# Attention messages split into two single-pass parts for the sparse sums on TensorE

## The chip, the core and the metric

The kernel runs on one core of one Trainium2 chip. What is measured is the device time of the whole program in microseconds (us). The program is a stack of four graph layers and four expert layers over 3125 nodes and 50,000 edges; this case touches only the first graph layer, an attention layer.

## What is computed

The attention layer of the reference, for each of four heads:

```python
z = h @ W[hd].T
e = leaky_relu((z @ a_src)[edge_src] + (z @ a_dst)[edge_dst], 0.01)
ex = exp(e - segment_max(e, edge_dst)[edge_dst])
den = segment_sum(ex, edge_dst)
alpha = ex / maximum(den[edge_dst], 1e-09)
out = segment_sum(alpha[:, None] * z[edge_src], edge_dst)
```

The kernel leaves the subtraction of the maximum out, sums `ex * z[edge_src]` (256 columns) and `ex` (4 columns) per destination node together, and divides at the end. All of it is float32.

## The kernel before

`edge_attention` (phase `att`) takes the destinations of the first 384 nodes (which have most edges, since the edges are sorted by destination and are dense there) as dense products: `dense_load` and `dense_exps` on ACT, `dense_weights` on DVE (L1711, L1714), `dense_sums` on PE (L1540). The rest of the edges are taken sparsely, in chunks of 4 x 125 edges. A group is four chunks, k = 0 to 3. There are 17 groups, so 68 chunks; the dense work is spread over the first 13 groups, one block behind chunk 0 and one behind chunk 2 of a group. A chunk's destinations lie in one window of 128 nodes, or in two; there are 90 pairs of chunk and window.

Every engine runs its own stream in program order, and semaphores tie the streams:

- **SP** loads the chunk's source indices and destination rows. **POOL** gathers the source rows into `got` with four indirect DMAs per chunk (L1485); the buffer of chunk c is free for chunk c + 4 once DVE has made its messages.
- **DVE**, in the turn of chunk c: `compare_rows` of chunk c + 2 (L1691, one for each window), `score` of chunk c + 1 (L1699 to L1705; it waits for PE's look-up), then the messages `msg` of chunk c (L1732, which waits for ACT's exponents), then for each window the one-hot matrix `hot` (L1739). The second window of a chunk uses the same buffer of `hot`, so it waits until PE has finished the first window's products. After chunks 0 and 2 `dense_weights` follows, which waits for ACT's exponents.
- **ACT**, in the turn of chunk c: `exponent` of chunk c + 1 (L1606), then for each window the copy of the sums from PSUM into `acc` (L1634, the eviction), then `dense_exps` (four activations, L1618 and L1619), ahead of them `dense_load` after chunks 0 and 2.
- **PE**, in the turn of chunk c: `look_up` of chunk c + 2 (L1506, L1511), then `gather_sums` of chunk c: for each window four products of `hot` (125x128, the weights) with `msg` (125x260, moving, L1524), and a closing product that adds the old `acc` (L1527), after which ACT evicts. After chunks 1 and 3 come the `dense_sums`.

A float32 product stands in the trace as two weight loads and two matmuls. Two later layers (L1056) already multiply operands of type fp32r, which stand there as one weight load and one matmul; their split is made by L1296, L1298 and L1299 on DVE.

Of the kernel before, what the change touches and what calls it, by code (L numbers as in the profile page):

```python
# [5 lines left out]
ALU = mybir.AluOpType  # L6
ACT = mybir.ActivationFunctionType
AX = mybir.AxisListType.X
F32 = mybir.dt.float32
I32 = mybir.dt.int32  # L10

N = 3125
P = 128
# [5 lines left out]
D = 256  # L19
H = D // 128  # L20
EDGES = 50000
HEADS = 4
HD = D // HEADS
# [430 lines left out]
EP = 125  # L454
# [863 lines left out]
CH = 4  # L1318
NCH = ETILES // CH
EC = CH * EP  # L1320
FW = HEADS * (HD + 1)
# [8 lines left out]
def edge_attention(K):  # L1330
    nc = K.nc
    BF16, FP16 = mybir.dt.bfloat16, mybir.dt.float16
    V = 2 * HEADS
    DN = DENSE * P
    HF = HD + 1
    with Phase(nc, "att") as ph:
# [4 lines left out]
        mine = ph.sb("mine", [P, T])  # L1341
        left = ph.sb("left", [P, T, V])
        table = ph.sb("table", [P, T, V, 3], BF16)
        zero = ph.sb("zero", [P, 512], BF16)
        rows = ph.sb("rows", [P, 4, EC], FP16)
        index = ph.sb("index", [EP, 4, CH], I32)
        got = ph.sb("got", [EP, 4, CH, FW])
        msg = ph.sb("msg", [EP, 4, CH, FW])
        hotT = ph.sb("hotT", [P, 2, EC], BF16)
        hot = ph.sb("hot", [EP, 4, CH, P])  # L1350
        bme = ph.sb("bme", [EP, 2, CH * V])
        sa, sb_, sm = (ph.sb(n, [EP, 4, CH, HEADS]) for n in ("sa", "sb", "sm"))

# [11 lines left out]
        ag = [ph.ps(f"ag{k}") for k in range(4)]  # L1365
        dn = [ph.ps(f"dn{i}") for i in range(2)]
        numbered, tabled, zeroed, x_in, stored, tick, passed = (ph.sem(n) for n in ("numbered", "tabled", "zeroed", "x_in", "stored", "tick", "passed"))
# [3 lines left out]
        hotT_made, hotT_used, summed, scored, exp_made, msg_made = (  # L1371
            ph.sem(n) for n in ("hotT_made", "hotT_used", "summed", "scored", "exp_made", "msg_made"))
        hot_made, hot_used, agged, evicted, all_in, step, closing, x_made = (
            ph.sem(n) for n in ("hot_made", "hot_used", "agged", "evicted", "all_in", "step", "closing", "x_made"))
        spread, shifted, lowered, ones_made, dense_in = (ph.sem(n) for n in ("spread", "shifted", "lowered", "ones_made", "dense_in"))
        block_in = [ph.sem(f"block_in{i}") for i in range(2)]
        dense_exp, dense_max, dense_w, dense_used = ([ph.sem(f"{n}{i}") for i in range(2)] for n in ("dense_exp", "dense_max", "dense_w", "dense_used"))
# [49 lines left out]
        with nc.Block() as block:  # L1427
# [61 lines left out]
            def _(e):  # L1489
# [3 lines left out]
                for v in range(2):  # L1493
                    for h in range(HEADS):
                        if v:
                            e.wait_ge(shifted, h + 1)
                        for w in range(DENSE):
                            ins = e.transpose(ag[h][:, w * P:(w + 1) * P], K.bm[:, v, h, w:w + 1].broadcast_to([P, P]), K.ident[:])
# [15 lines left out]
                    windows(e, of_chunk, pair)  # L1514

                def gather_sums(c, k, of_chunk):
                    e.wait_ge(msg_made, c + 4)
                    e.sem_inc(passed, 1)

                    def pair(w, p, again):  # L1520
                        e.wait_ge(hot_made, p + 1)
                        e.wait_ge(evicted, p + 1 + 3 * again)
                        for i in range(CH):
                            ins = e.matmul(ag[k][:, 0:FW], hot[:, k, i, :], msg[:, k, i, :], start=i == 0, stop=False)  # L1524
                        ins.then_inc(hot_used, 1)
                        e.wait_ge(evicted, p + 4)
                        e.matmul(ag[k][:, 0:FW], K.ident[:], acc[:, bass.ds(w, 1), :].rearrange("p a f -> p (a f)"), start=False, stop=True).then_inc(agged, 1)  # L1527
                    windows(e, of_chunk, pair)
# [52 lines left out]
                for p, of in enumerate(PAIRS):  # L1581
# [3 lines left out]
                    for n, t in enumerate(of):  # L1585
                        for h in range(H):
                            ins = e.transpose(xT_ps[:, (n * H + h) * P:(n * H + h + 1) * P], acc[:, t, h * 128:(h + 1) * 128], K.ident[0:P, 0:P])
# [6 lines left out]
            def _(e):  # L1594
# [8 lines left out]

                def exponent(c, k):
                    e.wait_ge(scored, c + 1)
                    e.activation(msg[:, k, :, D:FW], sm[:, k, :, :], ACT.Exp).then_inc(exp_made, 1)  # L1606

                def dense_load(t, i, n):

# [14 lines left out]
                def body(r, dense, final):  # L1624
                    word = window_words(e, r, first_g)
                    for k in range(4):
                        c = 4 * r + k
                        if not (final and k == 3):
                            exponent(c + 1, (k + 1) % 4)
                        of_chunk = word(k)  # L1630

                        def pair(w, p, again):
                            e.wait_ge(agged, p + 1)
                            e.copy(acc[:, bass.ds(w, 1), :].rearrange("p a f -> p (a f)"), ag[k][:, 0:FW]).then_inc(evicted, 1)  # L1634
                        windows(e, of_chunk, pair)
                        if dense == "both" and k < 2:
                            if k == 0:
                                dense_load(2 * r - 1, 0, r - 1)
                            dense_exps(2 * r - 1, 0, (2 * k, 2 * k + 1))
                        if dense and k >= 2:  # L1640
                            if k == 2:
                                dense_load(2 * r, 1, r)
                            dense_exps(2 * r, 1, (2 * k - 4, 2 * k - 3))
                        if final and k == 3:
                            e.wait_ge(evicted, of_chunk[1] + of_chunk[2] + 4)
                            e.sem_inc(all_in, 1)
# [22 lines left out]
            def _(e):  # L1669
# [52 lines left out]
                def body(r, dense, final):  # L1722
                    word = window_words(e, r, first_g)
                    for k in range(4):
                        c = 4 * r + k
                        if not (final and k >= 2):
                            compare_rows(k + 2, r + (k + 2) // 4, word(k + 2))
                        if not (final and k == 3):
                            score(c + 1, (k + 1) % 4, r + (k + 1) // 4, word(k + 1))
                        of_chunk = word(k)  # L1730
                        e.wait_ge(exp_made, c + 1)
                        e.tensor_tensor(msg[:, k, :, 0:D].rearrange("p c (h f) -> p c h f", h=HEADS), got[:, k, :, 0:D].rearrange("p c (h f) -> p c h f", h=HEADS),  # L1732
                                        msg[:, k, :, D:FW].rearrange("p c (h a) -> p c h a", a=1).broadcast_to([EP, CH, HEADS, HD]), ALU.mult).then_inc(msg_made, 1)
                        own = column(K.dst_col, r, first_g, k).rearrange("p (c a) -> p c a", a=1).broadcast_to([EP, CH, P])

                        def pair(w, p, again):

                            e.wait_ge(hot_used, p + 1 + 3 * again)
                            e.tensor_tensor(hot[:, k, :, :], nodes[:, bass.ds(w * P, P)].rearrange("p (a n) -> p a n", a=1).broadcast_to([EP, CH, P]), own, ALU.is_equal).then_inc(hot_made, 1)  # L1739
                        windows(e, of_chunk, pair)  # L1740
                        if dense == "both" and k == 0:
                            dense_weights(1, r)
                        if dense == "both" and k == 2:
                            dense_weights(0, r)
# [813 lines left out]
```

## Time and profile before

| | |
|---|---|
| median of three runs | 3979.9 us (3979.58 to 3987.86) |
| the profiled execution, its own time | 3982.68 us |
| its span in the trace | 3980.9 us |
| busy over the span: PE, DVE, ACT, POOL | 2940.1, 2075.6, 1085.5, 925.1 us |
| phase `att`, chunk loop | about 925 to 1475 us of the span |
| of it with dense work / without | 925 to 1372 (52 chunks) / 1372 to 1475 (16 chunks) |

The program is a sequence of phases with a barrier between them, so a phase's length adds to the whole directly. Inside the loop an engine's busy time is the time of its instructions; what it waits for is listed by the instruction that it waits at and by what ended the wait. "issue" is idle time in which the engine waited for nothing that the profile shows, such as its own register and branch instructions.

### The profile page before, as it was taken

The page shows a single profiled execution, that of the slowest core. Times are in us where ns is not written, and L with a number is a line of the kernel's source. Part 1 is how long each engine was busy: PE and PEld are TensorE (multiplying, and loading weights), DVE is VectorE, ACT ScalarE, POOL GpSimd, SP SyncE. Part 2 cuts the span into 40 slices and gives each one's busy share as a digit, 9 for nine tenths or more (in the row PEclk, how much of TensorE's full clock was granted, in tenths as well). Part 3 has the DMA queues.
Part 4 walks back from the last instruction along what each step waited for, and adds up shares of the span by engine and source line. Part 5 has one row for each costly group of instructions (what it writes and reads, how often), then busy time and mean ns, then how long its engine had stood idle before and what let it go on. Part 6 is the DMA issues. An engine that isn't in the chain of part 4 may idle for free. (4 is left out here: it accounts for less than half of the span.)

```text
span 3980.9 us, 61040 instructions
## 1 busy us (share of the span) xinstructions
PE 2940.1 (74%) x15652; PEld 2353.9 (59%) x15653; DVE 2075.6 (52%) x4349; ACT 1085.5 (27%) x2483; POOL 925.1 (23%) x704
## 2 busy tenths in 40 slices
PE   3366666535777766994699789996886995797895
PEld 2133333324666646992355689995785883596784
DVE  5799999984655555446533521114266223435322
ACT  1033344432333211331232223332431222242221
POOL 0000000007776640330000023331000662000463
PEclk9798777766888776998899799998886997897998
DMA  2432333334443326652555466662963773685676
GB/s 76 166 112 93 110 132 132 132 116 124 105 104 90 88 71 228 185 151 74 208 174 163 183 180 182 184 175 83 327 229 126 188 190 100 218 289 190 160 189 192
DMA packets 358348, 619.12 MB, mean 156 GB/s; under 512 B 68052, under 2 KB 287640, under 8 KB 340600
## 3 DMA queue, kind: packets, MB, share of 16 engines
q1 hardware_dynamic: 268184, 521.04, 38.9%
q0 software_dynamic: 73216, 88.13, 11.9%
q10 hardware_dynamic: 16800, 8.20, 0.9%
q8 instruction: 67, 1.10, 0.1%
q14 instruction: 81, 0.66, 0.1%
HBM read 452.64 MB, written 167.39 MB: 156 GB/s over the span
## 5 line engine op out<-in xcount | busy, mean ns | idle before, releaser
L2400 ACT ACTIVATE blk_hidT<-blk_h,blk_w 128x128 f32<-128x128 f32 x1152 | 328.4, 368 | 865.0 <-PE blk_h L2358 865.0
L2358 PE MATMUL blk_h<-blk_xT,blk_w 128*128 128x128 f32 x4608 | 555.7, 278 | 0.0
L2358 PEld LDWEIGHTS blk_h<-blk_xT,blk_w 128*128 128x128 f32 x4608 | 538.2, 194 | 0.9
L2368 PE MATMUL blk_y<-ffn_w,blk_hidT 128*128 x2304 | 530.2, 380 | 0.0
L2322 POOL DMA_INDIRECT blk_xg<-xn,gidx x200 | 196.0, 980 | 1364.5 <-POOLq L68 1187.5
L771 PE MATMUL cnt_acc<-cnt_hot_cell,cnt_hot_src 125*128 x1216 | 302.1, 407 | 249.5 <-DVE cnt_hot_cell L878 248.3
L2433 DVE TENSOR_TENSOR blk_y<-blk_y,ffn_b 128x256 f32<-128x256 f32 x200 | 84.9, 425 | 718.7 <-PE blk_y L2368 711.1
L2368 PEld LDWEIGHTS blk_y<-ffn_w,blk_hidT 128*128 128x128 f32 x2304 | 423.5, 191 | 49.1 <-issue 0.7
L2333 POOL DMA_INDIRECT xres<-blk_y,sidx x200 | 316.9, 1585 | 581.9 <-DVE blk_y L2436 397.9
L1485 POOL DMA_INDIRECT att_got<-feat,att_index x272 | 389.3, 1431 | 158.2 <-issue 84.0
L771 PEld LDWEIGHTS cnt_acc<-cnt_hot_cell,cnt_hot_src 125*128 x1216 | 136.0, 112 | 409.1 <-issue 366.5
L855 DVE CUSTOM_DVE_ANT_0 cnt_junk<-cnt_a_row,cnt_gone 128x3200 bf16<-128x3200 f32 x100 | 347.7, 3484 | 17.3 <-ACT cnt_gone L796 11.3
L1524 PE MATMUL att_ag<-att_msg,att_hot 125*128 125x260 f32 x720 | 249.3, 506 | 104.9 <-DVE att_hot L1739 56.7
L1056 PE MATMUL agg_p<-agg_counts,agg_upper 128*128 128x416 f32 (+1 forms) x800 | 284.3, 355 | 47.3 <-ACT agg_counts L1157 36.5
L1076 PE MATMUL agg_p<-agg_wgt,agg_feat 128*128 128x384 f32 (+1 forms) x800 | 272.5, 505 | 17.1 <-DVE agg_wgt L1291 14.9
L1056 PE MATMUL agg_p<-agg_counts,agg_lower 128*128 128x416 f32 (+1 forms) x800 | 282.3, 353 | 0.0
L1524 PEld LDWEIGHTS att_ag<-att_msg,att_hot 125*128 125x128 f32 x720 | 171.3, 250 | 152.5 <-issue 88.0
L878 DVE TENSOR_SCALAR cnt_hot_cell<-cnt_cells,cnt_offset,edges_key 125x800 f16 x608 | 254.7, 481 | 0.0
L1076 PEld LDWEIGHTS agg_p<-agg_wgt,agg_feat 128*128 128x128 f32 x800 | 153.7, 192 | 135.2 <-issue 41.9
L823 ACT COPY cnt_strip<-cnt_acc 128x400 f32<-128x400 f32 x200 | 88.7, 495 | 506.3 <-PE cnt_acc L776 506.3
L1157 ACT CAST agg_counts<-agg_block 128x1664 fp32r<-128x1664 f32 (+1 forms) x100 | 151.0, 1535 | 227.9 <-PE agg_p L1056 130.4
L1056 PEld LDWEIGHTS agg_p<-agg_counts,agg_upper 128*128 128x128 f32 x800 | 156.3, 195 | 52.1 <-issue 39.8
(399 smaller groups left out, 3855.0 us busy)
## 6 DMA issues: line engine op xcount, KB each, us to landing
blk_w<-in_L_w1b SPq DMA_DIRECT2D x88, 1028.0 KB
blk_w<-in_L_w1b SPq DMA_DIRECT2D x112, 514.0 KB
agg_block<-adj SPq DMA_DIRECT2D x50, 832.0 KB
adj<-cnt_strip SPq DMA_DIRECT2D x25, 1600.0 KB, 7.1
adjT<-cnt_counts SPq DMA_DIRECT2D x25, 1600.0 KB, 10.5
agg_block<-adj SPq DMA_DIRECT2D x50, 768.0 KB
agg_block<-adjT SPq DMA_DIRECT2D x25, 832.0 KB, 4.4
agg_feat<-feat SPq DMA_DIRECT2D x150, 128.0 KB, 4.3
```

What stands on the lines that cost most here:

```text
L771: ins = e.matmul(acc[i % 2][h][:, 0:HALF], hot_src[:, at, n, :].rearrange("p a d -> p (a d)"), hot_cell[:, at, n, h * HALF:(h + 1) * HALF] ...
L855: e.tensor_tensor_reduce(junk[:, h % 2, :], a_row[:, h, :], gone[:], 1.0, -FAR, ALU.subtract, ALU.max, top_j[:, k, h:h + 1]).then_inc(top_ ...
L878: ins = e.tensor_scalar(hot_cell[:, into, n, :].rearrange("p a d -> p (a d)"), cells[:], offset[:, bass.ds(w, 1)], K.key[:, bass.ds(t + n, ...
L1056: ins = e.matmul(ps[4 * i + c][0:M, 0:n], part_[:, s, i * M:(i + 1) * M], counts[:, s, c0:c0 + n], start=isinstance(t, int) and t == 0 and ...
L1076: ins = e.matmul(ps[4 * i + c][0:M, 0:n], feat[:, k, i * M:(i + 1) * M], rhs, start=isinstance(t, int) and t == 0, stop=isinstance(t, int) ...
L1485: e.indirect_dma_start(got[:, k, i, :], None, K.feat, bass.IndirectOffsetOnAxis(ap=index[:, k, i:i + 1], axis=0)).then_inc(gathered[k], 16)
L1524: ins = e.matmul(ag[k][:, 0:FW], hot[:, k, i, :], msg[:, k, i, :], start=i == 0, stop=False)
L2322: e.indirect_dma_start(xg[:, b % B4, :], None, K.xn, bass.IndirectOffsetOnAxis(ap=K.gidx[:, b:b + 1], axis=0)).then_inc(gathered[b % B4], 16)
L2333: e.indirect_dma_start(K.xres, bass.IndirectOffsetOnAxis(ap=K.sidx[:, b:b + 1], axis=0), y[:, b % B4, :], None, bounds_check=bound, oob_is ...
L2358: ins = e.matmul(h_ps[s][c // 4][:, (c % 4) * 128:(c % 4 + 1) * 128], w1[:, s4, h * F + c * 128:h * F + (c + 1) * 128], xT[:, s, h, :], st ...
L2368: ins = e.matmul(y_ps[s][:, 0:D], hidT[:, s, c, :], w2[:, bass.ds(x_, 1), c, :].rearrange("p a f -> p (a f)"), start=c == 0, stop=c == FC - 1)
L2400: e.activation(hidT[:, s, c, :], h_ps[s][c // 4][:, (c % 4) * 128:(c % 4 + 1) * 128], func, bias=w1[:, s4, H * F + c:H * F + c + 1]).then_ ...
```

## The change

`msg` is no longer multiplied as float32. For each chunk DVE cuts it with a bit mask (the low 12 of the 32 bits are cleared) into `top12`, and subtracts that from `msg` to get `lower`; ACT copies `top12` into `upper`. `upper`, `lower` and `hot` have the type fp32r. PE multiplies `hot` with `upper` and with `lower` and adds both into the same sums. The buffers of `msg` go from four to two, and `top12`, `upper` and `lower` have two each. Three semaphores are new: `topped` (DVE to DVE and to ACT), `halved` (DVE to PE) and `raised` (ACT to PE). The closing product stays float32.

```diff
-        msg = ph.sb("msg", [EP, 4, CH, FW])
+        msg = ph.sb("msg", [EP, 2, CH, FW])
+        top12 = ph.sb("top12", [EP, 2, CH, FW])
+        upper, lower = ph.sb("upper", [EP, 2, CH, FW], F32R), ph.sb("lower", [EP, 2, CH, FW], F32R)
-        hot = ph.sb("hot", [EP, 4, CH, P])
+        hot = ph.sb("hot", [EP, 4, CH, P], F32R)
...
                 def gather_sums(c, k, of_chunk):
-                    e.wait_ge(msg_made, c + 4)
+                    e.wait_ge(halved, c + 1)
+                    e.wait_ge(raised, c + 1)
...
                         for i in range(CH):
-                            ins = e.matmul(ag[k][:, 0:FW], hot[:, k, i, :], msg[:, k, i, :], start=i == 0, stop=False)
+                            for part in (upper, lower):
+                                ins = e.matmul(ag[k][:, 0:FW], hot[:, k, i, :], part[:, k % 2, i, :], start=i == 0 and part is upper, stop=False)
...
                             exponent(c + 1, (k + 1) % 4)
+                        e.wait_ge(topped, c + 1)
+                        e.sem_inc(passed, 1)
+                        e.copy(upper[:, k % 2, :, :], top12[:, k % 2, :, :]).then_inc(raised, 1)
                         of_chunk = word(k)
...
+                        e.wait_ge(msg_made, c + 4)
+                        e.tensor_scalar(top12[:, k % 2, :, :].bitcast(I32), msg[:, k % 2, :, :].bitcast(I32), -4096, None, ALU.bitwise_and).then_inc(topped, 1)
+                        e.wait_ge(topped, c + 1)
+                        e.tensor_tensor(lower[:, k % 2, :, :], msg[:, k % 2, :, :], top12[:, k % 2, :, :], ALU.subtract).then_inc(halved, 1)
```

On DVE, the turn of the first chunk before the change; `edges_win_i` is the table from which an engine loads the chunk's windows:

```order
L1705 TENSOR_TENSOR att_sm<-att_sa,att_sb 125x16
L1401 TENSOR_LOAD edges_win_i
L1401 ISA x2
L1732 TENSOR_TENSOR att_msg<-att_got,att_msg 125x4x256
L1408 UNCONDITIONAL_BRANCH
L1408 ISA
L1738 REGISTER_ALU
L1739 REGISTER_ALU
L1739 ISA
L1739 TENSOR_TENSOR att_hot<-att_nodes,edges_dst_col 125x512
```

The same place after the change:

```order
L1714 TENSOR_TENSOR att_sm<-att_sa,att_sb 125x16
L1405 TENSOR_LOAD edges_win_i
L1405 ISA x2
L1741 TENSOR_TENSOR att_msg<-att_got,att_msg 125x4x256
L1744 TENSOR_SCALAR att_top<-att_msg 125x1040
L1746 TENSOR_TENSOR att_lower<-att_msg,att_top 125x1040
L1412 UNCONDITIONAL_BRANCH
L1412 ISA
L1751 REGISTER_ALU
L1752 REGISTER_ALU
L1752 ISA
L1752 TENSOR_TENSOR att_hot<-att_nodes,edges_dst_col 125x512
```

The mask and the subtraction now stand between the messages and the one-hot matrix of every chunk.

On ACT, the same turn before the change (two `exponent`s stand together there, of chunks 0 and 1):

```order
L1606 ACTIVATE att_msg<-att_sm 125x4x4 x2
L1401 ISA
L1401 TENSOR_LOAD edges_win_i
L1401 ISA x2
L1408 UNCONDITIONAL_BRANCH
L1408 ISA
L1634 REGISTER_ALU
L1634 ISA
L1634 COPY att_acc<-att_ag 128x260
```

And after it:

```order
L1612 ACTIVATE att_msg<-att_sm 125x4x4 x2
L1638 CAST att_upper<-att_top 125x1040
L1405 ISA
L1405 TENSOR_LOAD edges_win_i
L1405 ISA x2
L1412 UNCONDITIONAL_BRANCH
L1412 ISA
L1643 REGISTER_ALU
L1643 ISA
L1643 COPY att_acc<-att_ag 128x260
```

The copy into `upper` stands behind the next chunk's exponent and ahead of this chunk's eviction, so also behind the dense exponents of the chunk before.

## Rows read from the trace of the kernel before

**Rows 1.** Windows view, chunk loop and its stretch without dense work.

```profile
core 0: us, PE busy (x) PEld busy (x) DVE busy (x) ACT busy (x) POOL busy (x), PEclk, DMA share, GB/s
925.00:1475.00 550.00, 407.47 (x1919) 335.75 (x1918) 302.03 (x565) 147.72 (x358) 379.68 (x265) 0.82 0.41 94
1372.00:1475.00 103.00, 76.24 (x313) 59.14 (x311) 46.32 (x107) 11.75 (x38) 58.24 (x46) 0.85 0.30 72
```

**Rows 2.** Groups, 925 to 1475: count, busy us, mean ns, idle before and releasers.

```profile
L1485 POOL DMA_INDIRECT att_got<-feat,att_index x265 | 380.6, 1436 | 146.4 <-DVE att_msg L1732 74.2 <-issue 72.2
L1524 PE MATMUL att_ag<-att_msg,att_hot 125*128 125x260 f32 x720 | 249.3, 506 | 104.9 <-DVE att_hot L1739 56.7 <-issue 28.3 <-ACT att_acc L1634 17.8
L1732 DVE TENSOR_TENSOR att_msg<-att_got,att_msg 125x1024 f32<-125x1024 f32 x68 | 83.1, 1222 | 21.1 <-ACT att_msg L1606 13.5 <-issue 7.6
```

**Rows 3.** Waits of DVE, 925 to 1475: us in total, times, longest.

```profile
DVE att_hot L1739 <- PE att_ag L1524: 87.0, 22, 5.8
DVE att_hotT L1691 <- issue: 48.2, 61, 1.5
DVE att_high_e L1711 <- ACT att_low_e L1619: 34.4, 16, 7.7
DVE att_bme L1699 <- issue: 33.1, 57, 1.2
DVE att_msg L1732 <- ACT att_msg L1606: 13.5, 9, 3.2
DVE att_sa L1702 <- DMA att_got<-feat,att_index: 8.7, 4, 2.7
```

**Rows 4.** Line L1296 and other single-input DVE work, and L1299: groups as above.

```profile
L1296 DVE TENSOR_SCALAR agg_top<-agg_feat 128x256 int32<-128x256 int32 x100 | 29.2, 292 | 207.2 <-PE agg_p L1056 143.3 <-DMA agg_feat<-feat 63.4 <-DVE agg_rstd L1216 0.4
L543 DVE CAST rng_val<-rng_raw 100x500 f32<-100x500 int32 x2 | 0.8, 418 | 18.2 <-DMA rng_raw<-in_dst 18.2
L1299 DVE TENSOR_TENSOR agg_lower<-agg_feat,agg_top 128x256 fp32r<-128x256 f32 x100 | 41.8, 418 | 0.0
```

**Rows 5.** Timeline, one dense turn: start us, us, engine, line.

```profile
1142.31 0.68 DVE L1739 TENSOR_TENSOR att_hot<-att_nodes,edges_dst_col 125x512 f32 x1
1143.23 3.23 PE L1524 MATMUL att_ag<-att_msg,att_hot 125*128 125x260 f32 x8 [1.54 <-DVE att_hot L1739]
...
1147.53 0.38 ACT L1634 COPY att_acc<-att_ag 128x260 f32 x1 [5.13 <-PE att_ag L1527]
...
1147.90 0.71 DVE L1739 TENSOR_TENSOR att_hot<-att_nodes,edges_dst_col 125x512 f32 x1
...
1149.42 0.60 ACT L1619 ACTIVATE att_low_e<-att_shift,att_a_low 128x384 f32<-128x384 f32 x1
...
1150.16 1.76 DVE L1711 TENSOR_TENSOR att_high_e<-att_high_e,att_low_e 128x1536 f32<-128x1536 f32 x1 [1.55 <-ACT att_low_e L1619]
1152.03 1.76 DVE L1714 SCALAR_TENSOR_TENSOR att_high_e<-att_high_e,att_block 128x1536 f32<-128x1536 f32 x1
```

**Rows 6.** Timeline, one window's products, at a low and at a high clock.

```profile
1120.83 3.10 PEld L1524 LDWEIGHTS att_ag<-att_msg,att_hot 125*128 125x128 f32 x8 [1.76 <-issue]
1120.84 3.83 PE L1524 MATMUL att_ag<-att_msg,att_hot 125*128 125x260 f32 x8 [1.68 <-issue]
...
1373.59 1.61 PEld L1524 LDWEIGHTS att_ag<-att_msg,att_hot 125*128 125x128 f32 x8 [0.39 <-issue]
1373.60 2.01 PE L1524 MATMUL att_ag<-att_msg,att_hot 125*128 125x260 f32 x8 [0.31 <-issue]
```

**Rows 7.** Line L1056, fp32r products of two later layers: duration ns min/median/max.

```profile
L1056 PEld LDWEIGHTS agg_p<-agg_counts,agg_lower x800: 187/188/334, 2798.0 to 3613.6; 128*128 128x128 f32 x160
L1056 PE MATMUL agg_p<-agg_counts,agg_lower x800: 333/351/549, 2798.3 to 3613.8; 128*128 128x416 f32 x80, 128*128 128x384 f32 x80
```

**Rows 8.** Line L1157, ACT copies from f32 into fp32r: groups as above.

```profile
L1157 ACT CAST agg_counts<-agg_block 128x1664 fp32r<-128x1664 f32 x50 | 78.6, 1587 | 145.0 <-DMA agg_feat<-feat 97.5 <-PE agg_p L1056 47.6
L1157 ACT CAST agg_counts<-agg_block 128x1536 fp32r<-128x1536 f32 x50 | 72.4, 1483 | 82.8 <-PE agg_p L1056 82.8
```

More of the change, by code:

```diff
@@ L1332, in edge_attention @@
     BF16, FP16 = mybir.dt.bfloat16, mybir.dt.float16
+    F32R = mybir.dt.float32r
     V = 2 * HEADS
@@ L1374, in edge_attention @@
             ph.sem(n) for n in ("hot_made", "hot_used", "agged", "evicted", "all_in", "step", "closing", "x_made"))
+        topped, halved, raised = ph.sem("topped"), ph.sem("halved"), ph.sem("raised")
         spread, shifted, lowered, ones_made, dense_in = (ph.sem(n) for n in ("spread", "shifted", "lowered", "ones_made", "dense_in"))
@@ L1605, in exponent @@
                     e.wait_ge(scored, c + 1)
-                    e.activation(msg[:, k, :, D:FW], sm[:, k, :, :], ACT.Exp).then_inc(exp_made, 1)
+                    e.activation(msg[:, k % 2, :, D:FW], sm[:, k, :, :], ACT.Exp).then_inc(exp_made, 1)
                 def dense_load(t, i, n):
@@ L1731, in body @@
                         e.wait_ge(exp_made, c + 1)
-                        e.tensor_tensor(msg[:, k, :, 0:D].rearrange("p c (h f) -> p c h f", h=HEADS), got[:, k, :, 0:D].rearrange("p c (h f) -> p c h f", h=HEADS),
-                                        msg[:, k, :, D:FW].rearrange("p c (h a) -> p c h a", a=1).broadcast_to([EP, CH, HEADS, HD]), ALU.mult).then_inc(msg_made, 1)
+                        e.tensor_tensor(msg[:, k % 2, :, 0:D].rearrange("p c (h f) -> p c h f", h=HEADS), got[:, k, :, 0:D].rearrange("p c (h f) -> p c h f", h=HEADS),
+                                        msg[:, k % 2, :, D:FW].rearrange("p c (h a) -> p c h a", a=1).broadcast_to([EP, CH, HEADS, HD]), ALU.mult).then_inc(msg_made, 1)
+                        e.wait_ge(msg_made, c + 4)
+                        e.tensor_scalar(top12[:, k % 2, :, :].bitcast(I32), msg[:, k % 2, :, :].bitcast(I32), -4096, None, ALU.bitwise_and).then_inc(topped, 1)
+                        e.wait_ge(topped, c + 1)
+                        e.tensor_tensor(lower[:, k % 2, :, :], msg[:, k % 2, :, :], top12[:, k % 2, :, :], ALU.subtract).then_inc(halved, 1)
                         own = column(K.dst_col, r, first_g, k).rearrange("p (c a) -> p c a", a=1).broadcast_to([EP, CH, P])
```

## Prediction

> **What bounds the kernel now.** The change touches one phase, so I read the windows view of its chunk loop first. The loop takes 550 us, in which PE is busy for 407, POOL for 380, DVE for 302 and ACT for 148 [rows 1]. By busy time PE would be the one to relieve. But a busy share says nothing of who waits for whom, so I read the groups and then DVE's own waits. PE's products (L1524) have 104.9 us of idle time ahead of them, 56.7 of it until DVE has made `hot`; POOL's gathers have 146.4, 74.2 of it until DVE has made the messages [rows 2]. So both wait for DVE. DVE in turn has about 248 us without work (550 less 302), and they fall into three kinds [rows 3]. Some 81 us (48.2 + 33.1) are "issue", its own register and branch instructions between the windows, which nobody can fill for it. Then 87 us stand before the 22 one-hot matrices of a second window, about 4 us each: DVE waits until PE has done the first window, PE could not start that window before DVE made its one-hot, so this is a handoff in a chain, not slack. Only the rest is real waiting for others that run beside it: 34.4 us for ACT's dense exponents, 13.5 for the small exponents, 8.7 for gathered rows. The loop's chain thus runs through DVE nearly all the time, with short handoffs to PE and ACT. Whatever is put into DVE's stream lengthens the loop, apart from what those 57 us (34.4 + 13.5 + 8.7) can swallow.
>
> **What PE gives back.** The number of weight loads and matmuls stays 720 each: two fp32r products take the place of one float32 product that stood as two passes. What can change is the time of a pass. At the high clock the eight weight loads of a window take 1.61 us and the last matmul ends at 2.01; at the low clock 3.10 and 3.83 [rows 6]. That is a pace of about 0.20 us a pass, (1.61 - 0.19) / 7, and 0.39 at the low clock, (3.10 - 0.34) / 7, with 0.19 and 0.34 for one load. The fp32r products of the later layers have weight loads of 0.188 us, at most 0.334 [rows 7], and these have to be made here too. So a pass can't come closer than 0.19 or 0.33 behind the last, and a window's eight passes save 8 x 0.01 = 0.1 us, or 8 x 0.06 = 0.5 us at the low clock. The last matmul is shorter as well, by 0.1 to 0.2 us. I take 0.2 us for a window at the high clock and 0.7 at the low one. For most of the 90 windows this hides, because PE then waits for DVE the longer. It counts where DVE waits for PE, in the 22 second windows: 4 to 15 us. The granted clock is 0.82 on average [rows 1], nearer to the high level, and longer pauses of PE can only lower it, so I take 0.4 us each, **9 us** saved.
>
> **What DVE gets.** Two instructions for each of the 68 chunks, over 1040 elements in a lane.
> - The mask. A mask over 256 elements of int32 takes 292 ns (L1296), and a cast over 500 takes 418 [rows 4], which makes 0.52 ns an element; 418 + 540 x 0.52 = 0.70 us. From above it is bounded by the two-input work, 1.24 us (next item). I take 0.70, since both rows are of the same kind of instruction.
> - The subtraction. The messages' multiplication over 1024 elements takes 1.222 us [rows 2]; 16 more elements give 1.24. That the result is fp32r costs nothing: over 256 elements it is 418 ns (L1299) [rows 4].
> - Two waits of DVE on itself (`msg_made`, `topped`). The chained pair in the dense work shows the price: L1711 ends at 1150.16 + 1.76 = 1151.92, L1714 starts at 1152.03 [rows 5], so 0.11 us each.
>
> That is 0.70 + 1.24 + 0.22 = 2.16 us a chunk, and 68 x 2.16 = **147 us**. Queued behind them are the chunk's `hot`, the next `compare_rows` and `score`, thus all that PE, ACT and POOL wait for. The fp32r type of `hot` adds nothing by the same row as above.
>
> **What swallows some of it.** The 34.4 us before L1711 are a race between DVE and the chain PE, eviction, dense exponents. In the sample, `hot` of one chunk ends at 1142.99 and ACT's exponents end at 1150.02, 7.0 us later; DVE was there at 1148.61 and waited 1.55 [rows 5]. With 2.16 us more on DVE it comes at 7.8 and would not wait. But ACT gets work as well (next item), so I take half, **17 us** (0 to 34). Of the 22.2 us for small exponents and rows I likewise take half, **11 us** (0 to 22).
>
> **What ACT gets.** One copy of 1040 elements a chunk. The casts of 1664 and 1536 take 1587 and 1483 ns [rows 8], 0.81 ns an element, so 1.08 us; 68 of them are 73 us, beside 148 busy in 550. As busy time it is hidden. As a place in the order it is not free: it stands behind the dense exponents of the chunk before, and PE's products now wait for it. In the sample ACT is done 7.0 us after the last `hot`, an exponent of 0.2 and the copy follow, so `upper` is ready after 8.3 us; the next `hot` on DVE is ready after 5.6 + 2.16 = 7.8. PE then starts about 0.5 us late. Where dense work lies between, DVE is over 3.5 us later and nothing is late. DVE feels PE's lateness in the second windows only: at 0.5 us in half of 22, **6 us** (0 to 20; the low clock gives more).
>
> **POOL** waits 74 us for DVE now and has 550 - 380 - 72 of room [rows 2]; with a longer loop it waits more. By the Trainium skill (SBUF — State Buffer, section Who interferes with whom) a DVE instruction in a two-port mode, as a masked tensor_scalar can be, locks descriptor work on GpSimd out for its whole length. That would make the gathers longer by at most the mask itself; 68 x 0.7 = 48 us more for POOL, an estimate, still leave it below the loop's new length.
>
> **The sum.** 147 - 9 - 17 - 11 + 6 = **116 us** on a profiled execution of 3982.7. The median of the runs is 3979.9, and the difference of 3 us is of the runs, not of the change, so I add to the median: **4096 us**. With every credit in full it is 147 - 15 - 34 - 22 = 76, so 4056. With the mask at 1.24 us (68 x 0.54 = 37 more), no credits but the 9, and 20 for late copies it is 195, so 4175.
>
> **Rivals.**
> - *PE paces the loop.* Then DVE's 147 us fit into its idle 248, and each of 90 windows shrinks by 0.2 to 0.7 us: 18 to 63 us, say 40, so 3940. For it speaks PE's busy time of 407; the low DVE share too. Against it: PE waits 56.7 us for `hot`, and 81 us of DVE's idle time are its own issue. It decides the other way once less than 9 us of DVE's 147 stay in the chain. The Trainium skill (Perfetto Trace Analysis, section Identifying the Most-Contended Engine) says to relieve the engine with the highest occupancy, TensorE judged by its weight loads. Here that order is POOL, PE's loads, DVE, and the waits put it the other way round. Chance 4%.
> - *DVE's work is hidden just so far that both sides cancel.* It needs about 138 us of cover, and 57 are there; 3972 to 3988. Chance 3%.
> - *The copy on ACT closes a ring.* `upper` waits for the dense exponents, PE for `upper`, the eviction for PE, the exponents for the eviction. In the sample one such turn would be 8.3 us and DVE's own 7.8, so they lie close. If both lengthen each other, the 34 us are not swallowed, and late starts cost 1 us in each of 52 chunks: 147 - 9 + 52 - 11 = about 180, so 4160. Chance 10%.
> - *The products don't get cheaper*, or fp32r passes are as long as float32 ones: 9 us more, 4105, within the range.
>
> **How the numbers follow.** The forecast, DVE's stream lengthens the loop and a part is swallowed, has 83%. I set the range to 4048 to 4150: the low end is the sum with all credits and a little, the high one takes the dearer mask or half of the ring. Outside 0.2% (8 us, about what a measurement can tell from no change): faster 4%, same 3%, slower 93%.
>
> **What would show it.** The loop, 550 us before, should take about 665. The mask should show 0.70 us, the subtraction 1.24, DVE busy about 434 in the loop. PE's wait for DVE and POOL's for the messages should grow, DVE's wait for the dense exponents shrink; the 22 second windows should wait 3.5 us or so. A wait of PE for ACT's copy above some 20 us would speak for the ring. I am wrong if the loop shortens, if DVE shows new idle time where its queue is full, or if time moves in other phases, which the change doesn't touch.

## The result, and the profile after

The changed kernel takes 4069.75 us (median of 4 runs, 4065.91 to 4072.36), the kernel before 3981.08 (median of 4). The ratio is 1.0219, with an interval of 1.0201 to 1.0236: slower by 89 us. The forecast was 4096 with a range of 4048 to 4150.

Nearly all of it lies in the chunk loop. Its end, the first copy of the dense sums into `acc`, moved from 1474.48 to 1562.27 us of the span, by 87.8 (first the line before the change, then the one after it):

```profile
1474.48 0.56 DVE L1750 COPY att_acc<-att_dn 128x384 f32<-128x384 f32 x1 [3.45 <-ACTq L1646]
```

```profile
1562.27 0.56 DVE L1763 COPY att_acc<-att_dn 128x384 f32<-128x384 f32 x1 [4.36 <-ACTq L1655]
```

What follows takes 2506 us in the trace of before and 2508 after. The windows view of the loop, which answers to [rows 1] with the same columns:

```profile
925.00:1562.00 637.00, 416.36 (x1915) 369.49 (x1915) 429.87 (x698) 215.99 (x425) 412.76 (x264) 0.57 0.34 81
```

DVE's busy time rises by 128 us (302 to 430), its idle time falls by 41 (248 to 207). Two other columns move. POOL is busy for 33 us longer, for which the forecast had set 48 as the most. TensorE's granted clock falls from 0.82 to 0.57, which is near the lower of its two levels, 1.2 of 2.4 GHz; the forecast had a fall, without a size.

The groups of the loop that answer to [rows 2] (line, engine, operation; count; busy us, mean ns; idle time ahead and what ended it):

```profile
L1489 POOL DMA_INDIRECT att_got<-feat,att_index x264 | 413.4, 1566 | 192.6 <-DVE att_msg L1741 122.9 <-issue 69.8
L1530 PE MATMUL att_ag<-att_upper,att_hot 125*128 125x260 f32 x360 | 162.2, 452 | 197.4 <-DVE att_hot L1752 111.2 <-ACT att_upper L1638 65.2 <-ACT att_acc L1643 14.0
...
L1746 DVE TENSOR_TENSOR att_lower<-att_msg,att_top 125x1040 fp32r<-125x1040 f32 x68 | 84.5, 1243 | 2.3
L1741 DVE TENSOR_TENSOR att_msg<-att_got,att_msg 125x1024 f32<-125x1024 f32 x68 | 83.1, 1222 | 9.7 <-issue 6.9 <-ACT att_msg L1612 2.8
L1638 ACT CAST att_upper<-att_top 125x1040 fp32r<-125x1040 f32 x68 | 71.4, 1050 | 29.2 <-DVE att_top L1744 29.0
...
L1744 DVE TENSOR_SCALAR att_top<-att_msg 125x1040 int32<-125x1040 int32 x68 | 47.8, 703 | 2.3
```

The new instructions have the predicted sizes: mask 0.703 us (0.70 said), subtraction 1.243 (1.24), ACT's copy 1.05 (1.08). The idle time ahead of mask and subtraction is 2.3 us each for 68 chunks, 0.03 us a wait.

DVE's waits in the loop, which answer to [rows 3]:

```profile
DVE att_hot L1752 <- PE att_ag L1530: 79.0, 22, 7.6
DVE att_hotT L1700 <- issue: 52.9, 63, 1.5
DVE att_bme L1708 <- issue: 33.5, 57, 1.2
DVE att_msg L1741 <- issue: 6.9, 12, 0.6
DVE att_high_e L1720 <- ACT att_low_e L1625: 6.5, 2, 6.3
DVE att_sa L1711 <- DMA att_got<-feat,att_index: 4.1, 2, 2.5
DVE att_bme L1708 <- PE att_lk L1515: 3.3, 8, 0.4
DVE att_msg L1741 <- ACT att_msg L1612: 2.8, 5, 0.6
```

The wait for the dense exponents went from 34.4 to 6.5, for the small ones from 13.5 to 2.8, for rows from 8.7 to 4.1: 43 of the 57 us are swallowed. The 22 second windows wait 79.0, hardly less than the 87.0 before.

A timeline of two turns (start us, us, engine, line; PEld is a weight load) shows both new chains:

```profile
1202.25 1.22 DVE L1741 TENSOR_TENSOR att_msg<-att_got,att_msg 125x1024 f32<-125x1024 f32 x1
...
1203.51 0.70 DVE L1744 TENSOR_SCALAR att_top<-att_msg 125x1040 int32<-125x1040 int32 x1
...
1204.24 1.24 DVE L1746 TENSOR_TENSOR att_lower<-att_msg,att_top 125x1040 fp32r<-125x1040 f32 x1
...
1205.40 0.68 DVE L1752 TENSOR_TENSOR att_hot<-att_nodes,edges_dst_col 125x512 fp32r x1
...
1207.70 0.57 PE L1530 MATMUL att_ag<-att_upper,att_hot 125*128 125x260 f32 x1
1207.85 0.33 PEld L1530 LDWEIGHTS att_ag<-att_lower,att_hot 125*128 125x128 f32 x1
...
1208.06 0.42 PE L1530 MATMUL att_ag<-att_lower,att_hot 125*128 125x260 f32 x1
1208.07 0.33 PEld L1530 LDWEIGHTS att_ag<-att_upper,att_hot 125*128 125x128 f32 x1
...
1209.36 0.42 PE L1530 MATMUL att_ag<-att_lower,att_hot 125*128 125x260 f32 x1
...
1213.90 0.60 ACT L1625 ACTIVATE att_low_e<-att_shift,att_a_low 128x384 f32<-128x384 f32 x1
1214.08 0.68 DVE L1752 TENSOR_TENSOR att_hot<-att_nodes,edges_dst_col 125x512 fp32r x1
...
1214.51 1.04 ACT L1638 CAST att_upper<-att_top 125x1040 fp32r<-125x1040 f32 x1
...
1216.21 0.57 PE L1530 MATMUL att_ag<-att_upper,att_hot 125*128 125x260 f32 x1 [5.12 <-ACT att_upper L1638]
```

First the stream of DVE: from the messages' start to that of `hot` it takes 3.15 us. Before, it took 1.14: in the turn of [rows 5] the messages start at 1141.17 and `hot` at 1142.31.

```profile
1141.17 1.22 DVE L1732 TENSOR_TENSOR att_msg<-att_got,att_msg 125x1024 f32<-125x1024 f32 x1
```

That is 2.01 us more a chunk, and 68 of them are 137. Then the copy: in the next chunk `hot` is ready at 1214.76, but ACT, which had the dense exponents to finish, ends the copy at 1215.55, and PE starts at 1216.21. 17 times in the loop it was the copy that released PE last. The eight passes of the first window start at 1207.70 and end at 1209.78, 2.08 us at the low clock (granted 0.50 from 1207 to 1210), where eight float32 passes took 3.83 [rows 6].

### The profile page after: what moved, and what is told of

Same layout as the page of the kernel before. It is cut to its first block and busy times, and to the rows that moved or that the text cites. A ratio compares the mean times of both kernels' runs of the same rounds, so it can differ in the third digit from the quotient of the medians.

```text
span 4070.6 us, 61347 instructions
## 1 busy us (share of the span) xinstructions
PE 2937.8 (72%) x15652; PEld 2381.6 (59%) x15653; DVE 2204.2 (54%) x4485; ACT 1153.8 (28%) x2551; POOL 959.1 (24%) x704
## 5 line engine op out<-in xcount | busy, mean ns | idle before, releaser
L771 PE MATMUL cnt_acc<-cnt_hot_cell,cnt_hot_src 125*128 x1216 | 292.7, 396 | 261.9 <-DVE cnt_hot_cell L878 260.3
L1489 POOL DMA_INDIRECT att_got<-feat,att_index x272 | 423.4, 1556 | 204.4 <-DVE att_msg L1741 122.9
L1056 PE MATMUL agg_p<-agg_counts,agg_upper 128*128 128x416 f32 (+1 forms) x800 | 284.4, 356 | 47.3 <-ACT agg_counts L1157 37.2
L1530 PE MATMUL att_ag<-att_upper,att_hot 125*128 125x260 f32 x360 | 162.2, 452 | 197.4 <-DVE att_hot L1752 111.2
L1056 PE MATMUL agg_p<-agg_counts,agg_lower 128*128 128x416 f32 (+1 forms) x800 | 282.7, 353 | 0.0
L1530 PEld LDWEIGHTS att_ag<-att_upper,att_hot 125*128 125x128 f32 x360 | 113.9, 316 | 219.6 <-issue 189.8
L1157 ACT CAST agg_counts<-agg_block 128x1664 fp32r<-128x1664 f32 (+1 forms) x100 | 151.1, 1535 | 226.2 <-PE agg_p L1056 128.9
L1056 PEld LDWEIGHTS agg_p<-agg_counts,agg_upper 128*128 128x128 f32 x800 | 156.9, 196 | 51.9 <-issue 39.0
```

The costliest lines, as they stand in the source:

```text
L771: ins = e.matmul(acc[i % 2][h][:, 0:HALF], hot_src[:, at, n, :].rearrange("p a d -> p (a d)"), hot_cell[:, at, n, h * HALF:(h + 1) * HALF] ...
L1056: ins = e.matmul(ps[4 * i + c][0:M, 0:n], part_[:, s, i * M:(i + 1) * M], counts[:, s, c0:c0 + n], start=isinstance(t, int) and t == 0 and ...
L1489: e.indirect_dma_start(got[:, k, i, :], None, K.feat, bass.IndirectOffsetOnAxis(ap=index[:, k, i:i + 1], axis=0)).then_inc(gathered[k], 16)
L1530: ins = e.matmul(ag[k][:, 0:FW], hot[:, k, i, :], part[:, k % 2, i, :], start=i == 0 and part is upper, stop=False)
```

## The experiments

All times are medians; each ratio is to the kernel before on the same chip, whose own medians there were 3980.6 to 3983.5, so differences between rows below carry some 3 us. "Dense first" and "two buffers" are explained where they come.

| | float32 products, no split | fp32r products, no split | split work, float32 products | the change: split, fp32r |
|---|---|---|---|---|
| order as it is | 3981.1 | 3945.3 | 4133.4 | 4069.8 |
| dense first | 3962.2 | 3931.1 | 4090.3 | 4058.1 |
| dense first, two buffers | 3925.9 | 3910.0 | not run | 3983.5 |

### The two halves of the change apart

**The split work with float32 products.** Mask, subtraction, copy and all waits stay; PE multiplies the uncut messages.

```diff
-        hot = ph.sb("hot", [EP, 4, CH, P], F32R)
+        hot = ph.sb("hot", [EP, 4, CH, P])
...
-                            for part in (upper, lower):
-                                ins = e.matmul(ag[k][:, 0:FW], hot[:, k, i, :], part[:, k % 2, i, :], start=i == 0 and part is upper, stop=False)
+                            ins = e.matmul(ag[k][:, 0:FW], hot[:, k, i, :], msg[:, k % 2, i, :], start=i == 0, stop=False)
```

> The changed kernel with its mask, subtraction, copy and waits all kept, but PE multiplies the uncut float32 message, as in the kernel before, so only the added work is left. If DVE's longer stream sets the loop, it takes as long as the changed kernel (4070) or 4 to 15 us longer, since float32 passes are a little dearer: 4070 to 4085. If it is the fp32r products, with a granted clock of 0.57 in the loop against 0.82 before, that cost the time, it comes out near the kernel before plus a part, 4000 to 4050, and the clock in the loop returns to about 0.8. If PE paced the loop, float32 products would cost 18 to 63 us more than the changed kernel: 4090 to 4130.

4133.44 us, ratio 1.0376 (1.0356 to 1.0397): 64 us above the change, and above all three ranges expected. So the work alone costs 150 us (3983.5 on that chip), and the cheaper products give 64 of them back. Its waits in the loop:

```profile
DVE att_hot L1751 <- PE att_ag L1529: 134.4, 22, 9.9
PE att_ag L1529 <- ACT att_upper L1637: 109.2, 33, 5.4
```

With the slower products PE is released by the copy in 33 windows instead of 17, and the second windows wait 134 us.

**fp32r products without the split.** Messages and `hot` are made as fp32r, and each message is multiplied twice, so PE has as many loads and products as in the change, and DVE and ACT nothing more than before.

```diff
-        msg = ph.sb("msg", [EP, 4, CH, FW])
+        msg = ph.sb("msg", [EP, 2, CH, FW], F32R)
-        hot = ph.sb("hot", [EP, 4, CH, P])
+        hot = ph.sb("hot", [EP, 4, CH, P], F32R)
...
-                            ins = e.matmul(ag[k][:, 0:FW], hot[:, k, i, :], msg[:, k, i, :], start=i == 0, stop=False)
+                            for part in range(2):
+                                ins = e.matmul(ag[k][:, 0:FW], hot[:, k, i, :], msg[:, k % 2, i, :], start=i == 0 and part == 0, stop=False)
...
```

> The other half alone: messages and one-hot matrices are fp32r, PE multiplies the same message twice in place of upper and lower (so the sums hold each message twice), and there is no mask, subtraction, copy or new wait. If PE's passes are only a little cheaper and mostly hidden: 3965 to 3980. If PE paces the loop: 3920 to 3960. If the fp32r products themselves pull the clock down and that costs time (closing products 0.64 for 0.39, dense sums 5.2 for 2.9 us): above 3985.

3945.27 us, ratio 0.9906 (0.9889 to 0.9924): 38 us faster than before. That lies in the range expected for a PE that paces the loop, but DVE's waits say where it comes from. The loop by the windows view, its longest wait of DVE, the group of its products, and three windows' products in the timeline, two at the high clock and one at the low:

```profile
925.00:1434.00 509.00, 385.44 (x1915) 342.92 (x1915) 301.38 (x562) 147.36 (x356) 381.02 (x263) 0.62 0.43 100
```

```profile
DVE att_hot L1742 <- PE att_ag L1527: 61.1, 22, 4.2
```

```profile
L1527 PE MATMUL att_ag<-att_msg,att_hot 125*128 125x260 f32 x720 | 172.6, 410 | 101.8 <-DVE att_hot L1742 65.0 <-issue 20.9 <-ACT att_acc L1637 15.9
```

```profile
1342.60 1.22 PE L1527 MATMUL att_ag<-att_msg,att_hot 125*128 125x260 f32 x8 [1.36 <-issue]
...
1350.41 1.22 PE L1527 MATMUL att_ag<-att_msg,att_hot 125*128 125x260 f32 x8 [0.93 <-DVE att_hot L1742]
1354.11 2.09 PE L1527 MATMUL att_ag<-att_msg,att_hot 125*128 125x260 f32 x8 [0.86 <-DVE att_hot L1742]
```

Eight fp32r passes take 1.22 us at the high clock and 2.09 at the low one; float32 took 2.01 and 3.83 [rows 6]. At the same clock a window saves 0.79 or 1.74 us, where the forecast had 0.2 or 0.7. Over all 90 windows the products take 1.92 us in the mean (172.6 / 90) after 2.77 (249.3 / 90 [rows 2]), 0.85 less. If PE paced the loop, 90 such gains would make 77 us, and 38 came. The new mean lies near the 2.09 of the low level, the old one nearer to the 2.01 of the high level, so more windows run at the low level than before, and that takes back a part of the saving. The second windows wait 26 us less (87.0 to 61.1), and the wait for the dense exponents falls from 34.4 to 20.8. And the granted clock falls to 0.62 without any work added on DVE or ACT. With the added work alone (the run before this one) it was 0.71, with both, in the change, 0.57. That fall is no net loss here: at 0.62 this kernel is faster than the one before at 0.82.

### The copy behind the dense exponents, and the mask

**Dense exponents first.** On ACT the chunk's dense loads and exponents are written ahead of its evictions, so that ACT does them while PE multiplies, and the next copy does not queue behind them.

```diff
-                        windows(e, of_chunk, pair)
                         if dense == "both" and k < 2:
...
                             dense_exps(2 * r, 1, (2 * k - 4, 2 * k - 3))
+                        windows(e, of_chunk, pair)
```

> The changed kernel with one thing moved: ACT does the dense loads and exponents of a turn ahead of its evictions instead of behind them, while it would wait for PE anyway. So the next copy into upper no longer stands behind them. PE's 65 us of waiting for the copy should go nearly to nothing. If those waits are hidden behind DVE but for the second windows: 4055 to 4068. If late copies cost about 1 us in every dense chunk: 4010 to 4030.

4058.12 us, ratio 1.0184 (1.0167 to 1.0201): 12 us faster than the change. PE's wait for the copy is nearly gone, and its wait for `hot` has taken the place:

```profile
PE att_ag L1530 <- DVE att_hot L1752: 159.8, 46, 7.7
...
DVE att_hot L1752 <- PE att_ag L1530: 69.7, 22, 5.0
...
PE att_ag L1530 <- ACT att_upper L1638: 4.2, 2, 2.3
```

**No mask.** DVE subtracts the message from itself, ACT copies the message: 0.70 us less DVE work a chunk, everything else as in the change.

```diff
-                        e.wait_ge(topped, c + 1)
+                        e.wait_ge(msg_made, c + 4)
...
-                        e.copy(upper[:, k % 2, :, :], top12[:, k % 2, :, :]).then_inc(raised, 1)
+                        e.copy(upper[:, k % 2, :, :], msg[:, k % 2, :, :]).then_inc(raised, 1)
...
-                        e.tensor_scalar(top12[:, k % 2, :, :].bitcast(I32), msg[:, k % 2, :, :].bitcast(I32), -4096, None, ALU.bitwise_and).then_inc(topped, 1)
-                        e.wait_ge(topped, c + 1)
-                        e.tensor_tensor(lower[:, k % 2, :, :], msg[:, k % 2, :, :], top12[:, k % 2, :, :], ALU.subtract).then_inc(halved, 1)
+                        e.tensor_tensor(lower[:, k % 2, :, :], msg[:, k % 2, :, :], msg[:, k % 2, :, :], ALU.subtract).then_inc(halved, 1)
```

> The changed kernel without the mask: ACT copies the uncut message into upper, and the subtraction takes the message from itself (so lower is zero and upper is the message as PE reads it). One DVE instruction of 0.70 us and its wait are gone in each of 68 chunks. If every microsecond on DVE counts in full: 68 x 0.73 = 50 us less, 4020. If part of it is given back as waits (those that the added work had swallowed, 43 us for 137): 4020 to 4040. If the copy on ACT or PE sets the pace, little is won: over 4050.

4059.02 us, ratio 1.0185 (1.0168 to 1.0202). DVE loses 68 x 0.73 = 50 us of stream (mask and its wait), and the time falls by 11. The rest turns into waits, those for the copy among them:

```profile
POOL att_got L1488 <- DVE att_msg L1740: 138.4, 33, 15.5
DVE att_hot L1749 <- PE att_ag L1529: 105.2, 22, 9.1
PE att_ag L1529 <- ACT att_upper L1637: 101.4, 24, 5.3
```

So one relief alone shows little: DVE's stream and the copy's chain are nearly equally long in the change, and each sets the end when the other is shortened.

**Both at once**, the edits of the last two together.

> The changed kernel without the mask (lower is zero, upper is the uncut message) and with ACT's dense work ahead of its evictions. Each alone gave 11 us. If DVE's stream and the copy behind the dense exponents are two chains of nearly the same length, each hides the other's relief, and together they give much more than 22: about 40 to 65 us less than the changed kernel, 4005 to 4030. If the two reliefs simply add: 4047. If something third (PE at a low clock in the second windows) holds the loop: over 4040.

4011.97 us, ratio 1.0081 (1.0066 to 1.0096): 58 us faster than the change, where the two alone gave 11 and 12. Against dense first alone it is 46, close to the 50 us of the mask. With the copies out of the way DVE's stream counts nearly in full.

### The four corners with dense first

**The kernel before with dense first**, the same three-line move.

> The kernel before with ACT's dense loads and exponents of a turn ahead of its evictions. If DVE's 34 us of waiting for the dense exponents are lost time there: 10 to 34 us less, 3948 to 3972. If these waits only stand in for waits that DVE would have for PE a little later (as in the run without the mask, where 50 us off DVE's stream gave 11): within 8 us of before, 3974 to 3990.

3962.16 us, ratio 0.9950 (0.9936 to 0.9963). The wait for the dense exponents, 34.4 us in [rows 3], is gone; the second windows take 24 of it back (87.0 to 111.0).

**The split work with float32 products, dense first.**

> All of the added work with float32 products (4133 us), and ACT's dense work ahead of its evictions. PE waited 109 us for the copy there and DVE 134 for PE. If late copies explain why the added work cost 150 us and not the 137 by which DVE's own stream grew: 4133 less 20 to 60, so 4075 to 4113. If the dear float32 passes in the second windows explain it, little changes: 4120 to 4135.

4090.29 us, ratio 1.0275 (1.0259 to 1.0291). Its wait for the second windows, and below it that of the kernel before with dense first:

```profile
DVE att_hot L1751 <- PE att_ag L1529: 99.4, 22, 6.5
```

```profile
DVE att_hot L1739 <- PE att_ag L1524: 111.0, 22, 7.6
```

This prices the ring of the forecast's third rival. Moving the exponents gives 43 us here (4133.4 less 4090.3), 18 in the kernel before, 12 in the change. The added work costs 128 us with dense first (4090.3 less 3962.2) and 150 without, so some 22 us of the split's price were late copies beyond what the move gives anyway. With fp32r products the split costs 125 (4069.8 less 3945.3) in the order as it is and 127 (4058.1 less 3931.1) with dense first: there the late copies add nothing.

**fp32r without the split, dense first.**

> fp32r products of the uncut message, made twice (so the sums hold each message twice), no split work, and ACT's dense work ahead of its evictions: against the float32 kernel with that order (3962) it shows what the fp32r passes alone are worth when the late exponents are out of the way. If they are worth 1.3 to 1.8 us in each of the 22 second windows and nothing elsewhere: 29 to 40 us, so 3922 to 3933. If only the first form's late evictions made them worth 38: 3945 to 3960. If every window gains: below 3900.

3931.13 us, ratio 0.9871 (0.9847 to 0.9895). Against float32 in the same order fp32r gives 31 us; with the split it gives 32 (4090.3 less 4058.1). Their second windows:

```profile
DVE att_hot L1742 <- PE att_ag L1527: 71.8, 22, 6.1
```

The wait falls by 39 us without the split (111.0 to 71.8) and by 30 with it (99.4 to 69.7): 1.8 and 1.35 us in each of the 22 second windows. The gain of 31 and 32 us stands there; no other wait of DVE falls by nearly as much.

### The clock

**A filler.** Twelve short bf16 products a turn, of zeros, to keep PE active while it waits. They change the computation: with them the output is off by 0.38 (relative error), though they write only to columns that no sum uses.

```diff
+                        for _ in range(12):
+                            e.matmul(dn[0][:, 392:512], zero[:, 0:P], zero[:, 0:120], start=True, stop=True)
                         gather_sums(c, k, word(k))
```

> The changed kernel with twelve bfloat16 products of zeros (120 columns) on PE in each turn, between the look-up and the sums, into columns that nobody reads; they take 0.6 to 1.3 us of PE's time where it mostly waits. If the low granted clock in the loop (0.57) is what the products' saving costs, the clock rises to 0.7 or more and the loop gets 10 to 30 us shorter: 4040 to 4060. If the clock is only a sign of PE's longer pauses and nothing waits for it: 4065 to 4085, the higher the more of the filler lies in the chain.

4075.78 us, ratio 1.0246 (1.0231 to 1.0262): no gain. PE is busy for 462 us instead of 416, and the clock rises only to 0.63:

```profile
925.00:1565.00 640.00, 462.15 (x2719) 409.56 (x2719) 430.48 (x698) 216.63 (x425) 413.13 (x263) 0.63 0.33 80
```

What the low clock costs the change stays open by this run. From the rows above a bound can be given for one part: at the high level an fp32r window is 0.87 us shorter (2.09 less 1.22), so the 22 second windows could give 19 us at most by the products that they wait for.

### Without the handoff in the second windows

**Two buffers for `hot`, in the kernel before with dense first.** The second window of a chunk gets a buffer of its own, so DVE need not wait for PE. The first window is written ahead of the loop over windows, which only the chunks with two enter.

```diff
+        def two_buffers(e, of_chunk, body):
+            first, many, earlier = of_chunk
+            body(first, earlier, 0, 0, hot)
+            with e.If(many > 1):
+                with e.Fori(1, many) as q:
+                    body((first + q).with_bounds(min_val=0, max_val=T - 1), earlier + q, 1, (q + 30) >> 5, hot2)
...
-                            e.wait_ge(hot_used, p + 1 + 3 * again)
+                            e.wait_ge(hot_used, p + 1 + 3 * third)
...
```

> The float32 kernel with ACT's dense work first and a second set of one-hot buffers, so that the second window of a chunk doesn't wait for PE to finish the first (the first window is written out ahead of the loop over the others, which adds a branch). DVE waited 111 us there in a kernel of 3962. If that wait is a handoff in the chain: 50 to 80 us less, 3880 to 3912, and then POOL (380 busy and 74 between its gathers) is the next to bound the loop. If DVE only waits elsewhere for PE instead: above 3945.

3925.88 us, ratio 0.9858 (0.9835 to 0.9882), with all products in float32: the fastest kernel here that makes the whole computation in float32, 1.4% below the kernel before and 3.5% below the change. The 111 us of the second windows are gone, and so is a part of "issue" ahead of `hotT` (47.0 to 22.1), probably since the first window no longer runs in a loop. But 36 us are won (3962.2 less 3925.9) and not the 50 to 80 expected, as new waits eat most of both:

```profile
925.00:1411.00 486.00, 382.91 (x1915) 317.65 (x1915) 298.48 (x562) 150.74 (x357) 372.33 (x264) 0.85 0.45 106
```

```profile
POOL att_got L1492 <- issue: 74.9, 246, 0.3
DVE att_sa L1709 <- DMA att_got<-feat,att_index: 46.2, 25, 4.9
...
DVE att_hotT L1698 <- PE att_lk L1518: 34.7, 17, 7.3
...
DVE att_bme L1706 <- PE att_lk L1518: 27.3, 17, 4.3
```

POOL is the next bound: 372.3 us busy and 74.9 of its own issue make 447 of 486. DVE now waits for gathered rows and for PE's look-ups.

**The same in the changed kernel, and in the one with fp32r and no split.**

> The same second set of one-hot buffers in the changed kernel with dense work first (4058, with 70 us of these waits). DVE's busy 430 us and some 95 us of its own issue then bound the loop: 525 to 565 of 623 us, so 3960 to 4000. The distance to the float32 kernel of the same form shows what fp32r is worth without second-window waits: if it is worth something only there, the distance is near the growth of DVE's stream, 100 to 137 us less what POOL already holds back in the other; if fp32r helps all windows, it is under 60.

> fp32r products of the uncut message, made twice (the sums hold each message twice), no split work, dense work first on ACT, and the second set of one-hot buffers. Against the float32 kernel of that form (3926) it shows what fp32r passes are worth when no second window waits. If they are worth something there alone: 3920 to 3930, the rest being POOL's gathers. If PE's passes still bound the loop there (DVE waited 62 us for look-ups behind them): 3895 to 3915. The split kernel of this form took 3984, so the split work alone then costs the distance to that.

The change reaches 3983.54 us, ratio 1.0006 (0.9995 to 1.0017), just where the kernel before stands; without the split it is 3909.99, ratio 0.9826 (0.9810 to 0.9843). Windows rows of the two, the change first:

```profile
925.00:1473.00 548.00, 404.28 (x1915) 359.03 (x1915) 427.80 (x699) 219.15 (x425) 420.94 (x264) 0.59 0.40 94
```

```profile
925.00:1398.00 473.00, 362.46 (x1915) 321.75 (x1915) 296.50 (x562) 151.79 (x357) 377.40 (x263) 0.67 0.45 108
```

fp32r alone is worth 16 us here (3925.9 less 3910.0), half of the 31 before, since the handoff is gone in which most of it counted. It is not nothing: by what was expected, 3910 means that PE's passes still hold the loop up there, and DVE's waits for look-ups fall from 62.0 us (34.7 + 27.3) to 38.8 while those for rows rise from 46.2 to 59.3. The split costs 74 (3983.5 less 3910.0) instead of 127 with one buffer (4058.1 less 3931.1): without it DVE waits 59.3 us for rows and 38.8 for look-ups, with it 5.2 and 14.4, so 79 us of idle time behind POOL and PE were there to hide it in. So in this form, too, the change loses: 58 us against float32. How these 58 divide between POOL's longer gathers and DVE's stream was not tried.

## Why the forecast was right, and where it was not

**The chain through DVE: right.** The instructions had their sizes, DVE's busy time came out at 430 us (434 said), and with the copies out of the way the mask alone was worth 46 of its 50 us, the whole split work 128 of 137. PE's wait for `hot` and POOL's for the messages grew, as said (56.7 to 111.2, 74.2 to 122.9).

**"So a pass can't come closer than 0.19 or 0.33 behind the last": wrong, the step that failed.** It took the length of one weight load for the least distance of two. But loads overlap: the eight passes from 1207.70 to 1209.36 in the timeline of the change follow each other every (1209.36 - 1207.70 - 0.36) / 6 = 0.217 us, after 0.36 for the first, though a load takes 0.33. The 9 us for "what PE gives back" measure 31 to 32 with dense first, 38 alone and 64 within the change; the late copies, which cost 22 us with float32 products and nothing with fp32r, make up most of the difference to 38. The step before it misled, too: it read a float32 product, two loads and two matmuls in the trace, as two passes of the same kind as fp32r's. The Trainium skill (FP8 and Floating Point Precision, section TensorE Precision Notes) counts true FP32 as "4 passes through PE array"; by that two fp32r products, if each is one such pass, would be half as long as one float32 product. The rows are near it: 2.09 against 3.83, 1.22 against 2.01.

**The copy on ACT: the mechanism right, the size of its wait not.** It was given 6 us (0 to 20), and the ring 10%. PE's wait for the copy is 65.2 us, past the 20 that the forecast named as the sign of the ring, and yet the time is 90 us under the ring's 4160. In the change, moving the exponents gave 12 us; with float32 products 43, of which 18 come without any split. So the ring shows with float32 products, and it is the cheaper products, mis-sized above, that keep it from setting the end.

**The credits: too small.** 28 us were taken for exponents and rows, "half" of 57; 43 were swallowed. The half was a choice without a row behind it.

**The waits of DVE on itself: 0.03 us, not 0.11**, 11 us less for 136 of them. The price had come from the dense pair [rows 5], and why that one shows more was not tried.

**The second windows: the right figure, from wrong parts.** 79.0 / 22 = 3.6 us (3.5 said). The added work with float32 products raises the waits from 87.0 to 134.4 us (99.4 with the exponents moved), and the cheaper products bring them down to 79.0. The relief was three to four times the 0.4 us a window that the forecast took (1.35 and 1.8), and the lateness from the copies was larger than said as well.

In all, 116 was forecast and 89 came. The work cost more than said (150 alone, against 147 - 17 - 11 + 6 = 125), PE gave back more (64 against 9), and the two errors of 25 and 55 partly cancelled. With the second alone the sum would have been 4041, below the range, so that the time fell into it was in part luck.

**POOL and the mask: as weighed.** The gathers lengthen, and it is the mask that does it (groups of POOL over the whole span, first the change, then without the mask):

```profile
L1489 POOL DMA_INDIRECT att_got<-feat,att_index x272 | 423.4, 1556 | 204.4 <-DVE att_msg L1741 122.9 <-issue 81.5
```

```profile
L1488 POOL DMA_INDIRECT att_got<-feat,att_index x272 | 393.7, 1447 | 220.8 <-DVE att_msg L1740 138.4 <-issue 82.4
```

1556 ns with it, 1447 without it, 1431 before: 272 x 0.109 = 30 us, under the 48 that the forecast set as the most. Subtraction and copy add 16 ns at most, and kernels without any of the three lie between 1409 and 1445, so that much is not clear of the differences among kernels. It should cost the change nothing, since POOL waits 123 us for DVE; what it costs where POOL is the bound was not tried.

**The rivals.** PE does not pace the loop: the change is 89 us slower though PE's products get shorter. But relieving PE is worth more than the forecast's 9 us, since the second windows hand it straight to DVE. The products do get cheaper. Nothing cancels out, except in the form with two buffers.

## What to carry to other kernels

An instruction put into the stream that sets the loop costs nearly its full length (here 128 of 137 us) once no other chain is as long, and cheaper work on another engine paid back mostly at the places where that stream waits for it; so count these places, and take the price of a pass from the distance between starts of the same kind, not from the length of a load. Where two chains are nearly equally long, relieving one shows almost nothing (11 and 12 us) and both together much (58), so try pairs before dropping either. Here the handoff was the thing to remove: an order that puts waiting work first and a second buffer gave 55 us with float32 products, where the change lost 89.

## What the runs showed of the hardware

- fp32r passes of 260 columns follow each other every 0.217 us at the low clock level while each load is shown with 0.33; eight of them take 1.22 us at the high level, 2.09 at the low, against 2.01 and 3.83 for the float32 passes.
- The granted clock fell with faster products alone, from 0.82 to 0.62, and the kernel was still faster by 38 us: here a lower mean clock came with a shorter time.
- The mask on DVE lengthens POOL's gathers by 30 us in all (1447 to 1556 ns each), the subtraction of nearly twice its length with ACT's copy by 4 at most (272 x 16 ns).
- Zeros written with start flags into columns 392 to 511 of a bank, while the dense sums of two heads run in its columns 0 to 389, gave an output that is off by 0.38. The Trainium skill (PSUM — Partial Sum Buffer, section The four PSUM rules) has a first product's flag reach the whole 2 KiB bank, whichever bytes it writes. The error agrees with that, though no run shows which sums were lost.
